# Extra fp16 matmuls on TensorE while the first stage of an adaLN block drains

## The edit

A stage `keep_warm` joins TensorE's list. It does nothing before step 16; in steps 16 to 19 it issues three 128x128 by 128x512 fp16 matmuls into bank 4 each time it comes up, six times in a step. It waits once, at step 16, for weights and activations that it reads. Nothing reads its output.

```diff
+            def keep_warm(t):
+
+                if not isinstance(t, int) or t < PAIRS:
+                    return
+                if t == PAIRS:
+                    pe.wait_ge(wsplit_done, WEIGHT_PIECES)
+                    pe.wait_ge(split_done, 1)
+                for k in range(3):
+                    M(bank[4], up_hi[:, k * P:(k + 1) * P], h2_hi[:, 0:PT], start=True, stop=True)
+
+            warm = (keep_warm, 0, DEEPEST - 1)
...
-            run_pairs(pe, ((turn1, 1), (router, 5), (turn3, 4), (project, 1), (gain_products, 1), (turn4, 5), (attention_out, 2)))
+            run_pairs(pe, ((turn1, 1), warm, (router, 5), warm, (turn3, 4), warm, (project, 1), warm, (gain_products, 1),
+                           (turn4, 5), warm, (attention_out, 2), warm))
```

## The program it belongs to

```python
h = _layernorm(x) * (1 + ca) + sa
x = x + ga * attn(h)      # conv, projection, scan over 256 steps, @ Wo
h = _layernorm(x) * (1 + cb) + sb
x = x + gb * ffn(h)

def ffn(xt):              # xt: 8192 x 128
    router_scores = softmax(xt @ Wr + br)
    fs = _grouped_routing_scores(router_scores)   # argsort over tokens, groups of 64, top_k
    up = einsum('td,edh->teh', xt, Wup) + bup
    gate = einsum('td,edh->teh', xt, Wgate) + bgate
    h = silu(up) * gate * fs[:, :, None]
    return einsum('teh,ehd->td', h, Wdown) + fs @ bdown
```

## Where the time went without the edit

| | before |
|---|---|
| device time, median of 3 runs | 944.28 us (941.15 to 944.39) |
| the profiled execution's own time | 943.94 us |
| its span in the profile | 942.1 us |
| mean granted TensorE clock | 0.897 |
| TensorE matmul busy | 762.6 us (81%), 3342 instructions |
| VectorE busy | 816.9 us (87%), 1322 instructions |
| ScalarE busy | 588.3 us (62%) |
| GpSimd busy | 649.1 us (69%) |
| chain that ended last, by engine | VectorE 52%, TensorE 40%, issue 3%, ScalarE 2% |

### Profiler output for the unedited kernel

One profiled execution on the slowest core, in us unless ns is written; L12 is line 12 of the kernel. 1 busy time (PEld: TensorE's weight loads), 2 busy tenths in 40 slices (PEclk: granted clock), 3 DMA queues, 4 the chain that ended last, 5 costly groups with the idle time before them and its releaser, 6 DMA issues.

```text
span 942.1 us, 15243 instructions
## 1 busy us (share of the span) xinstructions
PE 762.6 (81%) x3342; PEld 373.1 (40%) x3342; DVE 816.9 (87%) x1322; ACT 588.3 (62%) x1104; POOL 649.1 (69%) x653
## 2 busy tenths in 40 slices
PE   4778788859999999999999910001499999999998
PEld 2335454544444444444444400001244444454543
DVE  4878978859999999999999997997798888888874
ACT  2556676749999999999999910000244455455543
POOL 1335556538999999999999920000278888898986
PEclk9788988959999999999999965555599999999999
DMA  7210000003544444455555414900268998889840
GB/s 254 79 57 0 0 0 0 1 0 149 207 203 201 200 200 200 200 204 204 205 204 205 202 67 91 355 0 0 71 223 293 290 291 268 290 289 288 277 151 23
DMA packets 61663, 151.76 MB, mean 161 GB/s; under 512 B 6406, under 2 KB 27974, under 8 KB 61126
## 3 DMA queue, kind: packets, MB, share of 16 engines
q1 hardware_dynamic: 51062, 143.11, 42.4%
q10 hardware_dynamic: 10576, 8.38, 2.8%
HBM read 76.23 MB, written 71.30 MB: 157 GB/s over the span
## 4 chain that ended last, share of the span: by engine, by line
DVE 52%; PE 40%; issue 3%; ACT 2%; DMA 1%; ACTq 1%; DVEq 1%; POOL 0%; POOLq 0%; SPq 0%
DVE sort_a L682 9%; DVE high_banks L687 8%; DVE high_banks L685 8%; DVE sort_a L683 8%; PE low_banks L1125 7%; PE low_banks L1278 6%; PE high_banks L1250 6%; PE high_banks L1255 4%; PE high_banks L1257 4%; PE high_banks L1256 4%; DVE sort_c L594 3%; PE high_banks L1160 2%; DVE high_banks L695 1%; DVE high_banks L693 1%; DVE sort_a L690 1%
## 5 line engine op out<-in xcount | busy, mean ns | idle before, releaser
L307 POOL TENSOR_TENSOR sort_b<-sort_a,sort_b 128x512 f16<-128x512 f32 x192 | 226.8, 1209 | 162.0 <-ACT sort_b L1045 159.1
L460 POOL TENSOR_TENSOR h_ring<-h_ring,s_scan 128x512 f32<-128x512 f32 x256 | 325.0, 1277 | 15.0 <-ACT h_ring L1017 8.9
L1045 ACT ACTIVATE sort_b<-sort_a 128x512 f16<-128x512 f32 x192 | 113.9, 624 | 135.1 <-DVE sort_a L887 116.9
L1011 ACT ACTIVATE s_scan<-low_banks,par 128x512 f32<-128x512 f32 x256 | 175.9, 687 | 1.0
L1017 ACT ACTIVATE h_ring<-low_banks,par 128x512 f32<-128x512 f32 x256 | 176.0, 687 | 0.6
L1278 PE MATMUL low_banks<-sort_c,sel 128*128 (+1 forms) x256 | 98.4, 387 | 9.3 <-DVE sort_c L828 5.6
L1178 PE MATMUL low_banks<-h_hi,up_hi 128*128 (+1 forms) x256 | 97.4, 381 | 0.7 <-ACT scores L993 0.7
L1179 PE MATMUL low_banks<-h_lo,up_hi 128*128 (+1 forms) x256 | 97.3, 380 | 0.0
L1180 PE MATMUL low_banks<-h_hi,up_lo 128*128 (+1 forms) x256 | 97.3, 380 | 0.0
L1178 PE MATMUL low_banks<-h_hi,gate_hi 128*128 (+1 forms) x256 | 97.3, 380 | 0.0
L1179 PE MATMUL low_banks<-h_lo,gate_hi 128*128 (+1 forms) x256 | 97.3, 380 | 0.0
(11 more groups left out here) (240 smaller groups left out, 1392.7 us busy)
## 6 DMA issues: line engine op xcount, KB each, us to landing
gated_up<-h_ring SPq DMA_DIRECT2D x128, 512.0 KB, 2.6
h_ring<-gated_up SPq DMA_DIRECT2D x32, 512.0 KB, 4.4
h_hi<-gated_up SPq DMA_DIRECT2D x32, 512.0 KB, 4.9
h_lo<-gated_up SPq DMA_DIRECT2D x32, 512.0 KB, 4.8
xres<-in_x SPq DMA_DIRECT2D x32, 128.0 KB, 2.3
up_hi<-gated_up SPq DMA_DIRECT2D x8, 512.0 KB, 4.2
up_lo<-gated_up SPq DMA_DIRECT2D x8, 512.0 KB, 5.2
gate_hi<-gated_up SPq DMA_DIRECT2D x8, 512.0 KB, 5.4
```

The costliest lines, as they stand in the source:

```text
L307: ops.tensor_tensor(act_lo[:, k % RING, :], act[:, k % RING, :], act_hi[:, k % RING, :], ALU.subtract).then_inc(done, 1)
L460: nc.gpsimd.tensor_tensor(h, h, silu_up[:, k % 4, :], ALU.mult).then_inc(gated_up, 1)
L1011: A(silu_up[:, k % 4, :], bank[k % 2][:], ACT.Silu, bias=bup_c[:, k:k + 1], scale=1.0 / W_SCALE).then_inc(silu_done, 1)
```

## Forecast, written ahead of the run

The prediction took one chain alternating between TensorE and VectorE, with VectorE's sort behind it, to set the end. Fillers at +3.85 us against -3.2 us from shorter operations gave net +0.6 us: 944.9 us, range 941.0 to 948.5.

## Timing with the edit

The kernel needs nearly the same time, 0.32% more.

The kernel with the change takes 946.24 us (median of 20 runs, 943.18 to 947.16) against 942.55 us (20 runs, 940.27 to 944.68). The ratio is 1.0032, with a 95% interval of 1.0023 to 1.0042: about 3.0 us slower (0.0032 times 942.55), against 0.6 us forecast. The means differ by 3.05 us and the medians by 3.69, since the runs of either kernel scatter over some 4 us. The profiled execution took 943.18 us, its span is 941.3 us.

The account below looks back on a forecast made before the run.

Parts of the forecast that it names:

- That the clock would hold: In the drain's later steps: the fillers keep TensorE busy enough that the granted clock stays at 1.00 instead of 0.50.
- The price of a filler: One added matmul on TensorE at clock 1.00 costs about 0.21 us, and three cost 0.65 us.
- Nine fillers ahead of the last projection, +1.9 us: In the step that still projects a pair, nothing on TensorE is idle, so nine fillers add 1.9 us.
- Three behind the last attention output delay the next router: +0.65 us: Three fillers queued on TensorE after the last attention output hold up the following router by 0.65 us.
- Together -3.2 us: Gain at full clock on the chain: last attention output 1.91 to 1.03, two routers 1.97 to 1.10, two transposes 0.3 each.
- Six ahead of the last router: +1.3 us: Six fillers before the last router, whose input is ready before they end, add 1.3 us.
- The third router is covered by VectorE's normalization: One more router in the drain is hidden behind VectorE's normalization, so no gain was counted for it.
- 3.85: Total filler cost on the chain in us: 1.9 ahead of the projection, 0.65 and 1.3 ahead of routers.
- That the sort would only move: VectorE's sort behind the drain only starts later, passing on the net +0.6 us unchanged.

## Afterwards

### Why the prediction was right in its direction and small in its size

**The main cause.** The change costs 3.0 us of 942.55 because its fillers, the 72 added matmuls, stand in TensorE's queue, which runs in order, ahead of operations on the chain, and because the full clock that they buy is worth only some 2 us there. In the drain, from the last pair's first transposes to the start of the sort, the fillers cost about 4.7 us and the clock gives back about 2.0; the drain grew from 33.57 to 36.27 us in the traces. With the fillers of step 16 left out, the kernel came to 0.9992 of its time before (0.9978 to 1.0007); with these eighteen alone it took 1.0025 times as long (1.0012 to 1.0037); with 36 fillers only in TensorE's gaps it took 0.9978 times as long (0.9966 to 0.9990). Below, pairs are counted from 0, so that 15 is the last. The transposes of a pair's scores come once for each pair, and the part to a pair is the time from the transposes of the pair before it to its own.

**That the clock would hold: right.** From 192 to 196 us the granted clock was 0.50, the lower of the two levels, and is 1.00 now. The Trainium skill, "TensorE: Matmul & The Clock Gate", section "Part 1: The HAM clock gate", says that the clock is throttled by default to 1.2 GHz and that activity releases it to 2.4 GHz. The traces agree, with 0.50 and 1.00 wherever a stretch holds one level. The price of a filler was right too: nine take 1.94 us on the chain, 0.216 us each. The same page of the Trainium skill, section "Wait — 56ns, not 53.3ns?", gives 215.7 ns from start to start for 512 columns at full clock. This trace agrees.

**Nine fillers ahead of the last projection, +1.9 us: right as a delay of the projection.** It ended 184.63 - 178.05 = 6.58 us into the drain before and 183.33 - 174.84 = 8.49 us after: 1.91 us more. No run has these nine alone, so how much of the 1.9 us would reach the scores without the fillers behind them is not shown.

**The other fillers of step 16 and the first three of step 17: the first term that was mis-sized.** The prediction counted nothing for them. On TensorE all of step 16 is back to back, so its eighteen fillers and the three behind step 17's empty first stage delay the router of pair 12 by their full length (it starts 12.52 us into the drain against 8.00). Before, that router had been done before VectorE asked for it, and VectorE's normalization and statistics set the time; now VectorE waits 0.94 us for it. The reduction that reads the router (L631), in the timeline of VectorE, of before and then of after:

```profile
188.75 0.41 DVE L631 TENSOR_REDUCE smx<-high_banks 128x4 f32<-128x256 f32 x1
```

```profile
188.51 0.42 DVE L631 TENSOR_REDUCE smx<-high_banks 128x4 f32<-128x256 f32 x1 [0.94 <-PE high_banks L1172]
```

So pair 12's scores are 2.98 us late, 16.14 us into the drain against 13.16, where 1.9 were counted. With the eighteen of step 16 alone they were 2.34 us late.

**"Three behind the last attention output delay the next router: +0.65 us": wrong in number and in effect.** That router is the one of pair 13. There are six, since a filler group whose neighbouring stage is empty is issued all the same. They cost nothing, because VectorE is busy: the part to pair 13 took 7.61 us with them and 7.60 us in the run with fillers only in the gaps. The timeline of VectorE, of before and then of after:

```profile
192.59 2.34 DVE L594 TENSOR_SCALAR sort_c<-xres,mv,rstd 128x128 f32<-128x128 f32 x4 [0.37 <-POOL rstd L426]
194.85 0.68 DVE L626 TENSOR_TENSOR xres<-low_banks,xres 128x512 f32<-128x512 f32 x1
...
196.85 0.42 DVE L631 TENSOR_REDUCE smx<-high_banks 128x4 f32<-128x256 f32 x1 [0.41 <-PE high_banks L1160]
```

```profile
192.36 2.34 DVE L594 TENSOR_SCALAR sort_c<-xres,mv,rstd 128x128 f32<-128x128 f32 x4 [0.37 <-POOL rstd L426]
194.62 0.68 DVE L626 TENSOR_TENSOR xres<-low_banks,xres 128x512 f32<-128x512 f32 x1
...
196.13 0.41 DVE L631 TENSOR_REDUCE smx<-high_banks 128x4 f32<-128x256 f32 x1
```

The residual (L626) starts 3.64 us after the transposes of pair 12 in both (194.85 - 191.21, 194.62 - 190.98), though the attention output that it reads took 1.91 us in the one and 1.03 in the other: VectorE first finishes a normalization of 2.34 us that begins while that output runs. Only the maximum of the logits (L631) comes 0.49 us sooner, no longer waiting 0.41 us for the router.

**"Together -3.2 us" from a shorter attention output, two routers and two transposes: the second term that was mis-sized.** The chain of waits before ran through the attention output, and the prediction took its whole shortening as a gain. But VectorE was ready at the same moment, so that the chain passed to it: of 0.9 us for the attention output and 0.87 for the router behind it, 0.5 us arrived. In the part to pair 14 nothing arrived (5.75 us in the run with fillers only in the gaps, 5.74 before). What came in full is the last router's step, 1.24 us in that run: 0.86 for the router, 0.25 for the transposes ahead of it and the rest for the bias product between them. With 0.24 us behind the last transposes it is about 2.0 us in all.

**"Six ahead of the last router: +1.3 us": right.** The part to pair 15 took 5.50 us with the six and 4.19 us in the run with fillers only in the gaps: 1.31 us. **"The third router is covered by VectorE's normalization": only as long as nothing stands ahead of it.** Nine fillers stood there, VectorE waited 0.30 us for the router, and the part to pair 14 grew from 5.74 to 6.13 us:

```profile
202.25 0.42 DVE L631 TENSOR_REDUCE smx<-high_banks 128x4 f32<-128x256 f32 x1 [0.30 <-PE high_banks L1172]
```

The terms as measured, for the fillers: 2.98 us up to pair 12's scores, 0.38 ahead of pair 14's router (6.13 against 5.75) and 1.31 ahead of the last, 4.67 us. For the clock: 0.51 us in the part to pair 13 (8.11 against 7.60), 1.24 in the part to pair 15 and 0.24 behind it, 1.99 us. The difference, 2.68 us, is within 0.02 us of the drain's growth, which is no check of its own, since the terms are differences of the same parts. Predicted were 3.85 and 3.2. The errors, 0.8 and 1.2 us, point the same way, so the net is 0.6 us in the one and 2.7 in the other. That the direction was right is luck in part: the net that was forecast is smaller than the error of either side. The forecast time, 944.9 us, was 0.6 us on top of the 944.28 us of three runs; the measured 946.24 us stands against 942.55 us, the median of twenty. That the sort would only move was right: from its start to the end it is 730.48 us before and 730.19 after.

### What to carry to other kernels

Work that keeps an engine's clock up belongs where that engine waits. In a queue that runs in order each filler delays what stands behind it by its full length, and only what another engine's work covers is free: of the 4.5 us of fillers ahead of pair 12's router 2.98 reached its scores, of the 1.9 us ahead of pair 14's 0.38, and of the 1.3 us ahead of the last all. A filler list written into a software pipeline runs on where the stages around it are empty, so lay it out step by step. When an operation on the chain gets shorter, look for the engine that would have been ready next; where two finish together, the gain is what the second leaves over, here 0.5 of 1.8 us.

### What the runs showed of the hardware that was not expected

With nine fillers behind the transposes of each of steps 17 to 19 and none elsewhere, the clock fell between 200 and 204 us, though no gap of TensorE since the drain began at 178.05 us was longer than 1.44 us; in the kernel before, it had fallen around a gap of 3.18 us. In the run with fillers in the gaps only, where the gaps of these steps were at most 0.63 us, it stayed at 1.00 until the last one, of 2.51 us. And a filler of 16 columns is cheap: with 16 columns in place of 512, the six ahead of the last router cost 0.14 us at a clock of 0.50, about 0.02 us each, against 0.216 us for one of 512 columns at 1.00.
